# Self-attention output product as twelve fp32r terms, and a new order at both ends of the stage

**Trace summary.** How to read it: one execution, slowest core, us unless ns; L and a number is a source line. 1 busy time by engine, 2 the same in 40 slices (tenths; PEclk the granted TensorE clock), 3 DMA queues, 4 the chain that set the end, 5 groups by cost and what they waited for, 6 DMA issues and landing times. The chain is left out here.

```text
span 1221.1 us, 30841 instructions
## 1 busy us (share of the span) xinstructions
PE 1172.8 (96%) x10336; PEld 975.3 (80%) x10336; DVE 910.4 (75%) x2060; ACT 544.9 (45%) x1721; POOL 607.3 (50%) x756
## 2 busy tenths in 40 slices
PE   6999999999999999999996799999999998999998
PEld 6868888888888787888864678878878787799998
DVE  5477787877878777878765787777777879766764
ACT  3444454444444444444442455454545555522221
POOL 0175665665666566665664544545544444412221
PEclk9999999999999999999998999999999998999999
DMA  9321111112111211121140200000000001000000
GB/s 340 119 68 56 56 62 58 52 52 69 53 52 52 66 56 53 53 69 52 52 156 1 104 1 1 1 2 2 1 2 1 1 1 36 1 1 18 17 17 19
DMA packets 26534, 57.21 MB, mean 47 GB/s; under 512 B 3136, under 2 KB 7616, under 8 KB 24768
## 3 DMA queue, kind: packets, MB, share of 16 engines
q1 hardware_dynamic: 26432, 55.96, 13.8%
HBM read 53.86 MB, written 2.10 MB: 46 GB/s over the span
## 5 line engine op out<-in xcount | busy, mean ns | idle before, releaser
L499 POOL TENSOR_TENSOR words<-words 128x384 f32<-128x384 f32 x128 | 131.2, 1025 | 225.0 <-DVE words L1201 225.0
L777 PE MATMUL ps<-rounded 128*128 128x256 f32 (+1 forms) x736 | 227.5, 309 | 4.0 <-DVE words L1305 1.9
L839 PEld LDWEIGHTS ps<-words 128*128 128x128 f32 x1536 | 183.3, 192 | 42.6 <-issue 32.9
L626 ACT ACTIVATE words<-ps,words 128x257 f32<-128x257 f32 x256 | 119.4, 472 | 211.6 <-DVE words L1184 211.6
L778 PE MATMUL ps<-rounded 128*128 128x256 f32 (+1 forms) x736 | 211.9, 288 | 0.0
L779 PE MATMUL ps<-rounded 128*128 128x256 f32 (+1 forms) x736 | 211.6, 288 | 0.0
L839 PE MATMUL ps<-words 128*128 (+1 forms) x1536 | 209.6, 285 | 0.0
L777 PEld LDWEIGHTS ps<-rounded 128*128 128x128 f32 x736 | 140.4, 191 | 14.9 <-issue 9.1
L778 PEld LDWEIGHTS ps<-rounded 128*128 128x128 f32 x736 | 140.7, 191 | 2.3
L779 PEld LDWEIGHTS ps<-rounded 128*128 128x128 f32 x736 | 140.5, 191 | 1.6
L1027 PE MATMUL ps<-words 128*128 128x256 f32 x512 | 125.8, 389 | 0.0
(11 more groups left out here) (109 smaller groups left out, 2433.7 us busy)
## 6 DMA issues: line engine op xcount, KB each, us to landing
words<-in_kvT SPq DMA_DIRECT2D x64, 257.0 KB, 2.7
words<-in_kvn SPq DMA_DIRECT2D x64, 256.0 KB, 2.8
words<-in_pairs SPq DMA_DIRECT2D x8, 1024.0 KB, 7.8
words<-in_x SPq DMA_DIRECT2D x2, 1024.0 KB, 9.7
words<-in_qS SPq DMA_DIRECT2D x1, 2048.0 KB, 10.0
words<-in_gu SPq DMA_DIRECT2D x2, 1024.0 KB, 11.0
words<-in_oS SPq DMA_DIRECT2D x1, 2048.0 KB, 7.7
out<-words SPq DMA_DIRECT2D x8, 256.0 KB, 2.1
```

Source lines behind the costliest of these rows:

```text
L499: nc.gpsimd.tensor_tensor(m1[:, i], m1[:, i], m2[:, i], ALU.add).then_inc(rope_added, 1)
L626: nc.scalar.activation(at[:, i, e], SC(t, p)[:, e], ACT.Exp, bias=nmax[:, i, e:e + 1], accum_out=rsum[:, i, e:e + 1]).then_inc(exp_done, 1)
L777: nc.tensor.matmul(o, wh, xh, start=first and j == 0, stop=False)
L839: last = nc.tensor.matmul(QB(i)[:, cols], A[:, kc, p, cols], hnT[:, kc, tok], start=kc == 0, stop=kc == KD - 1)
```

**Starting point.**

| | before |
|---|---|
| median of 3 runs | 1222.56 us |
| the profiled execution, its time | 1222.94 us |
| its span in the profile | 1221.1 us |
| TensorE matmul busy | 1172.8 us (96%) |
| TensorE weight load busy | 975.3 us (80%) |
| VectorE busy | 910.4 us (75%) |
| ScalarE busy | 544.9 us (45%) |
| GpSimd busy | 607.3 us (50%) |
| output product (L1027), busy | 125.8 us, 512 matmul records (two for each fp32 matmul) |

**Task.**

```python
x = x + xattn(_layernorm(x), ctx_512)      # 16 heads over 257 context rows, low rank, rope
x = x + attn(_layernorm(x))                # 32 query heads, 8 key/value heads of 64, causal, rope
x = x + ffn(_layernorm(x))                 # silu(x @ w_gate.T) * (x @ w_up.T) @ w_down.T, hidden 1024

# attn, cut (s = 32)
q = (h @ q_w.T)                            # (b, s, 2048), rope on every head
k = (h @ down_w.T) @ upk_w.T, h @ kr_w.T   # rope on 32 of 64 dims of each head
v = (h @ down_w.T) @ upv_w.T
attn = softmax(causal(q k / 8))            # per sequence and head
out = (attn @ v).transpose(0, 2, 1, 3).reshape(b, s, 2048)
return out @ o_w.T                         # the output product
```

**Patch.**

- The output product takes four products of three fp32r terms: high and low halves of the attention output (`ctxH`, `ctxL`) and of the output weights (`WOH`).
- ScalarE copies the attention output once, rounding it to `ctxH`; VectorE subtracts that from PSUM into `ctxL`. To make the one copy possible, the block-diagonal weights `bd` get another column order. All four copies into `bd` are ScalarE's; before two were VectorE's.
- The query weights are loaded at the start of cross-attention, to a place of their own, and the high parts are cast in the first cross-attention tile. Remainders are still taken in the last tile.
- TensorE interleaves the first two self-attention steps with the last three cross-attention ones.
- The output weights are split in the first self-attention block. Gate and up weights are split after the last query projection (the high parts take the place of the query weights), down weights in the last block. The first feed-forward step comes after four draining self-attention steps; before, after two.

```diff
-        for start, end, kinds in ((0, W0, "f"), (W0, W1, "fr"), (W1, U0, "f"), (U0, ARENA, "fr"), (ARENA, WORDS, "fr")):
+        for start, end in ((0, W0), (W0, W1), (W1, U0), (U0, ARENA), (ARENA, WORDS)):
...
+        WQS = place(ARENA + 8192, KD, SG, 2 * P)
...
-        ctxS = carve(2, 4, P)
+        ctxH = rplace(top[0], 2, 4, P)
+        ctxL = [rplace(hnT0 + i * NTOK, 4, P) for i in range(2)]
...
-        WD = rplace(ARENA, 2, HC, D)
-        WGU = rplace(ARENA + 4096, 2, KD, 2, HC * P)
+        WGU = [rplace(ARENA, KD, 2, HC * P), rplace(a0, KD, 2, HC * P)]
+        WOH = [rplace(ARENA + 4096, SC_PAIRS, D), rplace(o0, SC_PAIRS, D)]
+        WD = rplace(ARENA + 8192, 2, HC, D)
...
 # f_tiles
-            s_step(NF, 0, False, True, 0)
-            for j in range(2):
-                s_step(NF, j + 1, False, True, 0)
-                step(0, j, True, False, True, False)
-            for r in range(3, LAG):
+            for r in range(LAG - 1):
                 s_step(NF, r, False, True, 0)
+            step(0, 0, True, False, True, False)
+            s_step(NF, LAG - 1, False, True, 0)
+            step(0, 1, True, False, True, False)
...
 # SyncE
             load_kv(1, 1, 0)
+            sp.dma_start(WQS, a["qS"]).then_inc(ld_s, 16)
...
             sp.wait_ge(qb_done, XP * NT)
-            sp.dma_start(WQS, a["qS"]).then_inc(ld_s, 16)
...
 # GpSimd, cross-attention step
-                if is_tile(t, NT - 1) and p in (0, 1, 4, 5, 6, 7):
-                    if p == 4:
+                if is_tile(t, 0) and 1 <= p <= 6:
+                    if p == 3:
                         pool.wait_ge(ld_s, 16)
-                    k = p if p < 2 else p - 2
-                    nc.gpsimd.tensor_copy(w_part(0, k), w_raw(k)).then_inc(w_hi, 1)
+                    nc.gpsimd.tensor_copy(w_part(0, p - 1), w_raw(p - 1)).then_inc(w_hi, 1)
+                if is_tile(t, NT - 1) and p == 6:
+                    split_lo(0, 0)
...
 # GpSimd, self-attention step
+                if cur and not prev and r >= 4:
+                    if r == 4:
+                        pool.wait_ge(ld_o, 16)
+                    four = slice(4 * r - 16, 4 * r - 12)
+                    nc.gpsimd.tensor_copy(WOH[0][:, four], WOS[:, four]).then_inc(wo_hi, 1)
...
 # ScalarE, self-attention step
-                    for b in range(BD_ACT):
-                        last = nc.scalar.copy(bd[32 * b:32 * b + 32, 1 - g, :, 64 * b:64 * b + 64],
-                                              TRS[32 * b:32 * b + 32].rearrange("p (g c) -> p g c", g=4))
+                    for b in range(BT):
+                        dst = bd[32 * b:32 * b + 32, 1 - g].rearrange("p k (c b s) -> p k c b s", c=2, b=BT)[:, :, :, b]
+                        last = nc.scalar.copy(dst, TRS[32 * b:32 * b + 32].rearrange("p (k c s) -> p k c s", k=4, c=2))
                     last.then_inc(bd_act, 1)
-                if alive(r, 4, cur, prev):
-
-                    act.wait_ge(sav_done, n - 3)
-                    at_least(act, sproj_done, n - 4)
-                    for k in range(2):
-                        src = AVS[:, k * 256:(k + 1) * 256].rearrange("p (b c s) -> p b c s", b=BT, c=2)
-                        dst = ctxS[:, g, 2 * k:2 * k + 2].rearrange("p c (b s) -> p b c s", b=BT)
-                        last = nc.scalar.copy(dst, src)
-                    last.then_inc(sctx_evac, 1)
                 if alive(r, 2, cur, prev):
                     act.wait_ge(sshifted, n - 1)
                     nc.scalar.activation(sm[:, g], sm[:, g], ACT.Exp).then_inc(sexp_done, 1)
+                if alive(r, 4, cur, prev):
+
+                    act.wait_ge(sav_done, n - 3)
+                    at_least(act, sproj_done, n - 4)
+                    nc.scalar.copy(ctxH[:, g].rearrange("p k t -> p (k t)"), AVS).then_inc(sctx_evac, 1)
...
-                if is_tile(u, NF - 1) and r < 4:
+                if is_tile(u, NF - 1) and r in (0, 2):
+
+                    if r == 0:
+                        act.wait_ge(ld_d, 16)
+                    rows = slice(4 * (r // 2), 4 * (r // 2) + 4)
+                    nc.scalar.copy(WD[:, 0, rows], rD[:, rows]).then_inc(wd_hi, 1)
+                if not cur and r < 2:
 
                     if r == 0:
                         act.wait_ge(ld_f, 32)
-                    nc.scalar.copy(WGU[:, 0, r // 2, r % 2], rF[r // 2][:, r % 2]).then_inc(wf_hi, 1)
+                        act.wait_ge(sqk_done, 8 * NF)
+                    for k in range(2):
+                        nc.scalar.copy(WGU[0][:, r, k], rF[r][:, k]).then_inc(wf_hi, 1)
...
 # TensorE
-                    at_least(pe, sctx_evac, n - 4)
+                    at_least(pe, sctx_lo, n - 4)
...
-                    pe.wait_ge(sctx_evac, n - 4)
+                    pe.wait_ge(sctx_lo, n - 4)
...
-                    for pr in range(4):
-                        last = nc.tensor.matmul(OPS[a], ctxS[:, 1 - g, pr], WOS[:, 4 * wm + pr],
-                                                start=wm == 0 and pr == 0, stop=wm == 3 and pr == 3)
+                    if not prev:
+                        pe.wait_ge(wo_lo, wm + 1)
+                    last = product(OPS[a], [(ctxH[:, 1 - g, pr], ctxL[1 - g][:, pr]) for pr in range(4)],
+                                   [(WOH[0][:, 4 * wm + pr], WOH[1][:, 4 * wm + pr]) for pr in range(4)],
+                                   first=wm == 0, last=wm == 3)
                     last.then_inc(sproj_done, 1)
...
-            s_tiles(pe, step, s_step)
+            for k in range(2):
+                step(NT, k, False, False, True, 0)
+                s_step(0, k, True, False, 0)
+            step(NT, 2, False, False, True, 0)
+            s_tiles(pe, s_step)
...
 # VectorE, self-attention step, ahead of the rope products
+                if alive(r, 5, cur, prev):
+
+                    if r == 5 and not prev:
+                        dve.wait_ge(u_lo, 2)
+                    dve.wait_ge(sctx_evac, n - 4)
+                    nc.vector.tensor_tensor(ctxL[1 - g].rearrange("p k t -> p (k t)"), AVS,
+                                            ctxH[:, 1 - g].rearrange("p k t -> p (k t)"), ALU.subtract).then_inc(sctx_lo, 1)
...
-                    for b in range(BD_ACT, BT):
-                        last = nc.vector.tensor_copy(bd[32 * b:32 * b + 32, 1 - g, :, 64 * b:64 * b + 64],
-                                                     TRS[32 * b:32 * b + 32].rearrange("p (g c) -> p g c", g=4))
-                    last.then_inc(bd_dve, 1)
```

More of the change, by code:

```diff
@@ L37 @@
 SU = 4
-BD_ACT = 2
 HC = 8
@@ L70, in perceiver @@
         regions = {}
-        for start, end, kinds in ((0, W0, "f"), (W0, W1, "fr"), (W1, U0, "f"), (U0, ARENA, "fr"), (ARENA, WORDS, "fr")):
-            if kinds == "fr":
-                with nc.sbuf_tensor(f"rounded{start}", [P, end - start], F32R) as t:
-                    regions[start, F32R] = end, t
+        for start, end in ((0, W0), (W0, W1), (W1, U0), (U0, ARENA), (ARENA, WORDS)):
+            with nc.sbuf_tensor(f"rounded{start}", [P, end - start], F32R) as t:
+                regions[start, F32R] = end, t
             regions[start, F32] = end, ctx.enter_context(nc.sbuf_tensor(f"words{start}", [P, end - start], F32))
@@ L122, in perceiver @@
         hn = carve(2, D)
+        assert top[0] == 4928
         hnT = carve(KD, NTOK)
@@ L144, in perceiver @@
         top[0] = a0
-        WQS = carve(KD, SG, 2 * P)
+        top[0] += KD * SG * 2 * P
         rF0 = carve(2, HC * P)
-        rD = rF0.rearrange("p a b -> p (a b)").rearrange("p (h d) -> p h d", h=HC)
         top[0] = o0
@@ L178, in perceiver @@
         xq = place(ARENA + 4096 + BT * L, 2, 2, BT, P)
-        rsp = place(ARENA + 8192, 2, P)
+        rsp = place(ARENA + 7424, 2, P)
+        WQS = place(ARENA + 8192, KD, SG, 2 * P)
         rq = place(s0, 2, 2, 4 * P)
@@ L196, in perceiver @@
         ctxT = place(top[0], XP, P)
-        ctxS = carve(2, 4, P)
+        ctxH = rplace(top[0], 2, 4, P)
+        top[0] += XP * P
+        hnT0 = 4928
+        ctxL = [rplace(hnT0 + i * NTOK, 4, P) for i in range(2)]
         rF = [rF0, carve(2, HC * P)]
@@ L204, in perceiver @@
         bd = carve(2, 4, BT * 64)
-        WD = rplace(ARENA, 2, HC, D)
-        WGU = rplace(ARENA + 4096, 2, KD, 2, HC * P)
+        WGU = [rplace(ARENA, KD, 2, HC * P), rplace(a0, KD, 2, HC * P)]
+        WOH = [rplace(ARENA + 4096, SC_PAIRS, D), rplace(o0, SC_PAIRS, D)]
+        WD = rplace(ARENA + 8192, 2, HC, D)
+        rD = place(ARENA + 8192 + HC * D, HC, D)
         hF = rplace(ARENA + 12288, 2, KD, 2 * FT)
@@ L284, in perceiver @@
         cx_evac = sem("cx_evac")
+        wo_hi = sem("wo_hi")
+        wo_lo = sem("wo_lo")
+        wd_hi = sem("wd_hi")
+        wd_lo = sem("wd_lo")
+        sctx_lo = sem("sctx_lo")
         w_hi = sem("w_hi")
@@ L358, in x_tiles, with s_tiles @@
                 step(NT - 1, p, False, True, True, 1)
[L361 to L368, removed]
+        def s_tiles(eng, step):
+            for r in range(2, 2 * SU):
```

(97 more changed lines are left out.)

11 lines of the change are left out of this document (removed).

**After the run.** Run time went up by 0.87%.

The changed kernel takes 1232.94 us (median of 4 runs, 1231.22 to 1234.04) beside 1221.21 us for the kernel before: ratio 1.0087, 95% interval 1.0071 to 1.0103. It is slower, where 1201.5 us was forecast and 1190 to 1212 given as the range.

A forecast was written before the change was run, and what follows sets the result against it. The prediction took TensorE to bound the self-attention stage. From 1222.6 us it subtracted 15 (shorter product) and 12 (first seam), added 4 (feed-forward seam) and 2 (casts and split): 1201.6; it predicted 1201.5 us, between 1190 and 1212.

The forecast's parts named there:

- the expected 15: Self-attention steps: the shorter output product was to save 0.22 us a step, a little more in sixteen, 15 us in all.
- TensorE is busy for all of the steady stretch, so each of the 64 steps gets shorter: Self-attention: TensorE, busy for all of 20.00 us at clock 1.00, bounds, so a shorter output product should shorten each step.
- The product costs about 0.22 us less a step: Output product to the following term: 1.74 us with twelve rounded terms instead of 1.94, taken as 0.22 us a step.
- ScalarE gains two copies and has room: Self-attention step: ScalarE, busy 10.70 of 20.00 us, was to take two more copies and have room for them.
- The new link copy, subtraction, product fits into the slack: Self-attention loop: a step's product is made one step later than its copy, so the new link should fit the slack.
- The forecast's slower case: Loop: VectorE's subtraction waits for ScalarE's longer queue, 0.5 us a step, 32 us, less 15 and 12, plus 6: 1234; chance 0.04.
- 12 us back at the first seam: Cross-attention to self-attention seam: early weight rounding and interleaved projections were to win 12 of 17 us lost to idle time and clock.
- 2 us for the early casts and the output weights' split: GpSimd's early casts and the output weights' split in the first block were to cost 2 us.
- that sum: Slower case's sum: 32 us lost in the loop, less 15 and 12, plus 6, giving 1234 us.
- 4 us at the feed-forward seam: Feed-forward seam: gate and up rounding after the last projection, no feed-forward step among the drain's first four, cost 4 us.
- its row of no idle time: Profile row from which the forecast took that the seam to the feed-forward showed no idle time before the change.

**Why the prediction was wrong.**

**The main cause.** The change took 16 us of TensorE's busy time away but put new work of the other engines into queues that TensorE waits on, in three places. In the steady blocks a rounding copy of 0.59 us went onto a chain through ScalarE that had ended only 0.3 to 0.4 us ahead of TensorE. Over five of them TensorE's busy time fell by 11.5 us (242.5 to 231.0) and its idle time grew by 12.4 (1.9 to 14.3), so that a share of some 9 us of the expected 15 became a loss of 0.9 (48.87 us a block before, 49.06 after). The first block grew by 11.0 us and the last stretch, from block 7 on, by 10.9: one-time roundings of weights stand there in the queues. Against that stand 9.3 us won at the cross-attention seam and 3.5 won between blocks 6 and 7: together the 10 us by which the span grew. The runs show about half of each end: casting the output weights at the head of GpSimd's steps took 4.8 us off the first block, rounding an eighth of the gate and up weights 5.1 off the last stretch. For the steady blocks, moving the rounding copy back ahead of the exponential, in a kernel with two of the four block copies on VectorE, took the block from 49.23 to 47.68 us. No run had all of these together.

**"TensorE is busy for all of the steady stretch, so each of the 64 steps gets shorter": the step that failed.** It was true of the profile before and false of the change. Steps come in pairs. From an even step's scores to the odd one's TensorE's work sets the time, and there the gain came: 5.35 to 5.03 us (6.74 to 6.42 with a value projection in it). From the odd step's scores to the even one's another chain runs beside TensorE. Two branches, VectorE's mask and maximum with GpSimd's shift, and TensorE's transposes with ScalarE's copies, meet at ScalarE's exponential, and ScalarE's key masks follow. It ended at 771.60 in a step where TensorE was ready at 771.89, so at most 0.3 us of that half could be gained (0.28 to 0.40 in steps like it); with the rounding copy between exponential and masks it took 6.47 us instead of 6.06, and the scores waited 0.66 us for the last mask. Leaving out four of the twelve terms in the odd steps, 15 us of matmuls, left the kernel at 1233.9 us (one run) and that stretch at 6.47.

**"The product costs about 0.22 us less a step": right as a cost, if anything too small, wrong as a gain.** In an odd step the value products start at 768.29 and the product's first term at 769.31, the second at 769.53, the rest 0.12 us apart. The first term behind the value products held 0.22 us, where the forecast took 0.30 from the old product's neighbour. The even half got 0.32 us shorter, and in the odd half TensorE was ready 0.25 us earlier (6.47 less its wait of 0.66, against 6.06).

**"ScalarE gains two copies and has room": wrong.** ScalarE was busy about half the time, but its room was not where the copies and masks stand. Yet the two extra copies alone weren't the hold-up: given back to VectorE they left the steady block at 49.23 us. In two odd steps of a block that made the way to the even scores 0.27 us shorter, in the two others up to 0.7 us longer, as VectorE, with the subtraction and two copies, then came later to the mask and maximum, and the exponential waited 1.22 us for GpSimd's shift. In the changed kernel the two branches ended within 0.03 us of each other there. The kernel took 1239.2 us, mostly for its first block (62.5 us instead of 57.3).

**"The new link copy, subtraction, product fits into the slack": right in steady blocks as to the product, wrong as to its company.** The copy delayed the masks behind it in ScalarE's queue. Moved behind the masks, it made VectorE's subtraction wait 1.98 us, so the slack of the link itself is short too: the block was 48.56 us.

**The forecast's slower case: the right time by luck.** It named 1234 us, near the measured 1232.94, but all its loss was to come in the loop, 0.5 us in each of 64 steps, from VectorE's subtraction waiting for ScalarE. Five steady blocks of the eight lost 0.9 us in all, what held them was the copy ahead of ScalarE's key masks, and the rest of the loss came at the two ends, for which that sum has 6 us.

**"12 us back at the first seam": right, a little large.** 9.3 us came, measured to the first value copy; 7.5 of them are TensorE's idle time (34.0 to 26.5 us). What the early rounding and what the interleaved steps gave wasn't told apart.

**"2 us for the early casts and the output weights' split": the one-time term most mis-sized.** The first block took 11.0 us more. VectorE stood 10.6 us in four waits for casts that GpSimd made last in its step, and TensorE's value product stood behind VectorE for 5.1 us in two waits, the longer 4.24. With the casts at the head of GpSimd's steps, the same work took 1226.35 us in all and the block 52.45 instead of 57.27 us. The other 6.2 us stay open; a lower clock is some 3 of them by estimate. The Trainium skill, "PSUM — Partial Sum Buffer", section "Engine vs sequencer instructions", says that the queues of ScalarE, VectorE and GpSimd are strictly first in, first out; by that rule one late operand holds all that follows, and the trace agrees with its wait of 3.04 us and the subtraction directly behind.

**"4 us at the feed-forward seam": too small.** It was 10.9 us in the last stretch, less 3.5 won in the block before: 7.4. That the 3.5 came because the gate and up rounding left that block is likely, and no run shows it. The forecast had read its row of no idle time rightly (TensorE was busy for all of 1060 to 1110), but TensorE's idle time in the last stretch grew from 6.4 to 16.4 us. Rounding an eighth of the columns gave 5.1 us back. TensorE's idle time there is followed by stretches at the lower of the two clock levels, 1.2 GHz. Behind the idle time before 1071, in the chain of waits that ended last, a 256-column term takes 0.21 us (0.12 at full clock):

```profile
1073.70 0.21 PE ps L790
1073.91 0.21 PE ps L791
1074.12 0.21 PE ps L789
```

The Trainium skill, "TensorE: Matmul & The Clock Gate", section "Wait — 56ns, not 53.3ns?", gives the distance of matmuls on a cold array as the columns divided by 1.2 GHz; for 256 that works out to an estimate of 0.213 us, and the trace agrees with its 0.21. How much of the remaining 5.8 us is the low clock and how much the order of the drain stays open; an estimate of the clock's price from the granted clock is 3 us.

**What to carry to other kernels.**

A bottleneck engine at 100% says what the time is now, not what it will be when its work shrinks: before counting a gain, follow the loop through the other engines and find how far ahead of the bottleneck the last one finishes (here 0.3 to 0.4 us), then see where in each queue the new instruction stands. An instruction belongs where its engine would wait anyway: here one copy moved past one exponential was worth 1.55 us a block. One-time work in a pipeline's first or last block costs the wait for its operand as well as its length, and all that stands behind it in that queue: here four subtractions of 1.23 us stood 10.6 us for their operands.

**What the runs showed of the hardware.**

On the same output product four fp32 matmuls of 256 columns took 1.64 us from start to the next stage, 0.41 us each; twelve fp32r ones stood about 0.12 us apart. The first fp32r term kept the second 0.22 us away behind the value products and 0.30 us away behind the old product, both fp32. Twelve fp32r terms, 1.52 us from the first to the term behind the last (769.31 to 770.83), are hence shorter than the four fp32 matmuls though there are three times as many. The low clock came behind idle time of TensorE, before the change as after it: before, 7.8 of 20 us idle from 640 on, then a clock of 0.75; after, 6.4 of 20 us idle from 1050 on, then a clock of 0.66 in the ten us behind, with 0.21 us from term to term.
